# Delta attention: value work and key turns moved three passes behind the keys

## The edit

The projection weights lie in two tiles, query and key weights, and value and gate weights, with a DMA each. Value projection, value convolution, and the turning of the keys to tokens are done for pair n = it - 3 in pass `it`, the turning of the values for pair r = it - 4; the own gates follow pair n too. The gram is scaled directly behind its sums on VectorE. The inverse's left products stand behind the first half of the second value projection. Fewer token buffers are kept (k_tok 2 for 5, v_tok 2 for 4).

```diff
-    KEYS, TOKENS, VALUES, GRAMS, SCALES, HEADS = 5, 5, 4, 4, 8, 3
+    KEYS, TOKENS, VALUES, GRAMS, SCALES, HEADS = 5, 2, 2, 4, 8, 3
 TensorE, one pass:
-                    products(0, 0, 0, 1)
-                    if it % 2 == 0 and has(a - 1):
-                        norms(a // 2 - 1)
+                    k_products(0, 0, 1)
+                    if has(r):
+                        turn_v(r, 0)
+                    k_products(0, 2, 3)
...
+                    if it % 2 == 1 and has(a):
+                        norms(a // 2)
                     if has(r):
                         grow(r, 0)
...
-                        turn_v(a - 1, 0)
-                    products(0, 0, 2, 3)
-                    if has(r):
-                        recall(r, 1)
-                    products(1, 0, 0, 1)
...
+                    k_products(1, 0, 1)
+                    if has(r):
+                        turn_v(r, 1)
+                        recall(r, 1)
+                    k_products(1, 2, 3)
...
                         grow(r, 1)
                     if has(n):
                         own_scores(n)
-                        blocks_left(n)
-                    products(0, 1, 0, 1)
+                    v_products(0, 0, 1)
                     if has(r):
                         recall(r, 2)
-                    products(0, 1, 2, 3)
+                    v_products(0, 2, 3)
+                    if has(n):
+                        turn_k(n, 0)
+                    if has(r):
+                        grow(r, 2)
+                    if has(a):
+                        gram(a)
+                    v_products(1, 0, 1)
+                    if has(n):
+                        blocks_left(n)
+                    if has(r):
+                        recall(r, 3)
+                    v_products(1, 2, 3)
                     if has(n):
                         blocks_new(n)
...
+                        turn_k(n, 1)
                     if has(r):
                         grow(r, 3)
                     if has(n):
+                        own_turned(n)
+                    if has(a) and a % 2 == 0:
+                        own_queries(a // 2)
+                    if has(n) and n % 2 == 0:
+                        own_gates(n // 2)
+                    if has(n):
+                        products_forward(n)
                         products_backward(n)
...
                     if has(r):
                         outputs(r)
 VectorE, one pass:
                     if has(r):
                         carry(r, 0)
                         reaches(r, LAST)
+                    if 0 < a < PAIRS:
+                        taps_k(a, 0)
...
                         carry(r, 2)
                         reaches(r, 5)
+                    if has(n):
+                        turned_inverse(n)
                     if has(a):
                         gram_sums(a)
+                        scaled_gram(a)
                     if has(r):
                         remain(r, 3)
                         back(r, 4)
                     if has(n):
-                        own_weights(n)
-                    if has(a):
-                        scaled_gram(a)
+                        taps_v(n, 0)
+                    if has(n):
+                        taps_v(n, 1)
                     if has(r):
                         carry(r, 3)
                         reaches(r, 4)
-                    if has(a):
-                        conv_taps(a, 1, 1, "v")
+                    if has(n):
+                        own_weights(n)
                     if has(a) and a % 2 == 0:
                         taps_q(a // 2)
```

More of the change, by code:

```diff
@@ L1097, in delta_attention @@
     LAST = Q8 - 1
-    Q, K, V, Z = range(4)
+    Q, K = V, Z = range(2)
     HALO = OWN + TAPS - 1
@@ L1138, in delta_attention @@
             own_decays = sb("own_decays", [P, BP, H, OWN])
-            weights = two("weights", [P, KT, 4, P])
+            key_weights, value_weights = two("key_weights", [P, 2, KT, P]), two("value_weights", [P, 2, KT, P])
             conv = two("conv", [P, SEQ])
@@ L1182, in delta_attention @@
             backward_out = [bank[:, 2 * P:2 * P + 3 * OWN].rearrange("p (c n) -> p c n", c=3) for bank in (block_bank, own_bank)]
-            once_in, w_in = sem("once_in"), [sem(f"w_in{d}") for d in range(2)]
+            once_in = sem("once_in")
+            key_weights_in, value_weights_in = ([sem(f"{n}_weights_in{d}") for d in range(2)] for n in ("key", "value"))
             pe_pre = Steps(sem("pe_pre"), each("x_t", TILES) + ["ba", "turn_ba", "sums", "decays"])
@@ L1188, in delta_attention @@
             own_in = sem("own_in")
[L1190 to L1197, removed]
+            pe_keys, pe_values = Steps(sem("pe_keys"), each("k_", S)), Steps(sem("pe_values"), each("v_", S))
+            act_keys, act_values = (Steps(sem(f"act_{n}"), [f"{m}_{s}" for s in range(S) for m in ("tap", "silu")]) for n in ("keys", "values"))
+            dve_keys, dve_values = (Steps(sem(f"dve_{n}"), [f"tap{k}_{s}" for s in range(S) for k in (1, 2, 3)]) for n in ("keys", "values"))
+            pe_gram = Steps(sem("pe_gram"), ["gram"])
+            pe_turn_k, pe_turn_v = Steps(sem("pe_turn_k"), ["k0", "k1"]), Steps(sem("pe_turn_v"), ["v0", "v1"])
+            act_turn_k, act_turn_v = Steps(sem("act_turn_k"), ["k0", "k1"]), Steps(sem("act_turn_v"), ["v0", "v1"])
             dve_gram = Steps(sem("dve_gram"), ["masked", "sums", "eps", "inv", "scales", "n_t"])
@@ L1259, in _, with key_weights_of, value_weights_of @@
                     sp.dma_start(x_own[rows(b % S), b // S, :], x_tok[P - OWN:P, b * TPB + TPB - 1, :]).then_inc(own_in, 16)
-                def weights_of(h):
+                def key_weights_of(h):
                     if h >= 2:
[L1264 to L1267, removed]
+                        sp.wait_ge(*pe_keys.now(2 * (h - 2) + 1, "k_1"))
+                        sp.wait_ge(*pe_query.now(h - 2, "q"))
+                    sp.dma_start(key_weights[h % 2][:, :, :, :].rearrange("p j c n -> p (j c n)"), A["qkvz"][h][:, 0:2 * KT * P]) \
+                        .then_inc(key_weights_in[h % 2], 16)
+                def value_weights_of(h):
+                    if h >= 2:
+                        sp.wait_ge(*pe_values.now(2 * (h - 2) + 1, "v_1"))
+                        sp.wait_ge(*pe_gate.now(h - 2, "z"))
+                    sp.dma_start(value_weights[h % 2][:, :, :, :].rearrange("p j c n -> p (j c n)"), A["qkvz"][h][:, 2 * KT * P:4 * KT * P]) \
+                        .then_inc(value_weights_in[h % 2], 16)
                 def diagonal(ap, n):
@@ L1310, in _ @@
                 for h in range(2):
-                    weights_of(h)
+                    key_weights_of(h)
+                for h in range(2):
+                    value_weights_of(h)
                 for it in range(PAIRS + 2):
                     if it % 2 == 0 and 2 <= it // 2 + 1 < H:
-                        weights_of(it // 2 + 1)
+                        key_weights_of(it // 2 + 1)
+                    if it % 2 == 1 and 2 <= it // 2 < H:
+                        value_weights_of(it // 2)
                     if it % 2 == 1 and has(it - 3):
@@ L1323, in _ @@
                         inverse_of(it - 2)
-                sp.wait_ge(*pe_project[1].now(PAIRS - 1, "v"))
-                sp.wait_ge(*pe_query.now(H - 1, "z"))
+                sp.wait_ge(*pe_values.now(PAIRS - 1, "v_1"))
+                sp.wait_ge(*pe_gate.now(H - 1, "z"))
                 sp.dma_start(w_out, A["w_out"].rearrange("(h p) n -> p h n", p=P)).then_inc(w_out_in, 16)
@@ L1330, in _ @@
             def _(pe):
-                for e in (pe_pre, *pe_project, pe_turn, pe_blocks, pe_own, pe_product, pe_scan, pe_out, pe_query):
+                for e in (pe_pre, pe_keys, pe_values, pe_gram, pe_turn_k, pe_turn_v, pe_blocks, pe_own, pe_product, pe_scan, pe_out, pe_query, pe_gate):
                     pe.sem_inc(*e.start())
@@ L1375, in own_decay_sums, with bank_free @@
                     mm.then_inc(*pe_pre.step("decays"))
-                def project(i, s, n, steps):
+                def bank_free(it, s):
+                    pe.wait_ge(*dve_keys.now(min(it - 1, PAIRS - 1), f"tap3_{s}"))
+                    pe.wait_ge(*dve_values.now(it - 1 - SOLVED, f"tap3_{s}"))
+                    if s == 0:
+                        pe.wait_ge(*dve_query.now(min((it - 1) // 2, H - 1), "tap3"))
+                        pe.wait_ge(*act_gate.now((it - 1 - SOLVED) // 2, "z"))
@@ L1379, in project, with project_k @@
+                def project_k(i, s, steps):
                     h, b = at(i, s)
                     for c in steps:
[L1381 to L1387, removed]
@@ L1388, in project @@
-                        mm = pe.matmul(project_bank[s][:, :], weights[h % 2][:, c, K + n, :], x_t[:, c, b, :],
+                        if c == 0:
+                            pe.wait_ge(key_weights_in[h % 2], 16 * (h // 2 + 1))
+                            bank_free(i, s)
```

(96 more changed lines are left out.)

152 lines of the change are left out of this document (56 added, 96 removed).

## The program it belongs to

```python
def _L1_attn_ref(hidden_states, W_qkv, conv_w, W_z, W_b, W_a, dt_bias, A_log, norm_weight, W_out):
    # q, k, v: silu(conv4(hidden_states @ W_qkv)); beta = sigmoid(x @ W_b)
    # g = -exp(A_log) * softplus(x @ W_a + dt_bias); q and k are divided by their norms
    def step(S, inp):
        q_t, k_t, v_t, g_t, b_t = inp
        S = S * jnp.exp(g_t)[..., None, None]
        kv_mem = jnp.einsum('bhk,bhkv->bhv', k_t, S)
        delta = (v_t - kv_mem) * b_t[..., None]
        S = S + jnp.einsum('bhk,bhv->bhkv', k_t, delta)
        o_t = jnp.einsum('bhk,bhkv->bhv', q_t, S)
        return (S, o_t)
    ...
    z = (hidden_states @ W_z).reshape(Bs, Ts, H, DV)
    o = o * jax.nn.silu(z)
    var = jnp.mean(o * o, axis=-1, keepdims=True)
    o = o * lax.rsqrt(var + EPS) * norm_weight
    return o.reshape(Bs, Ts, VAL_DIM) @ W_out
```

## The kernel as it stood

| | |
|---|---|
| median of three runs | 2141.93 us |
| the profiled execution's own time | 2138.94 us |
| its span, slowest core | 2137.4 us (cores 2113.8 to 2137.4) |
| granted TensorE clock, by core | 0.913 to 0.921 of full |
| TensorE matmul busy | 1767.6 us, 83% of the span |
| VectorE busy | 1115.4 us, 52% |
| ScalarE busy | 809.3 us, 38% |
| GpSimd busy | 613.7 us, 29% |
| delta stage, first pass to last | about 838 to 1961 us |

### Its profile

How to read it: one execution, slowest core, us unless ns; L and a number is a source line. 1 busy time by engine, 2 the same in 40 slices (tenths; PEclk the granted TensorE clock), 3 DMA queues, 4 the chain that set the end, 5 groups by cost and what they waited for, 6 DMA issues and landing times. The chain is left out here.

```text
span 2137.4 us, 39723 instructions; the slowest of 8 cores (2113.8 to 2137.4 us)
## 1 busy us (share of the span) xinstructions
PE 1767.6 (83%) x12352; PEld 997.1 (47%) x12352; DVE 1115.4 (52%) x2419; ACT 809.3 (38%) x1661; POOL 613.7 (29%) x1325
## 2 busy tenths in 40 slices
PE   8999969888657766869998999999989998846874
PEld 3444424443323333435555555555555555535552
DVE  0554366677556662435655565555555554523136
ACT  1111126765646663324344443434344433412011
POOL 1101101111034441045433454533344533340000
PEclk9999979998888997889999999999999999955987
DMA  8000015100000001011111111111101111122700
GB/s 224 20 20 1 0 47 170 40 31 31 16 9 1 1 1 53 5 40 45 40 43 46 25 33 46 41 43 44 39 19 46 44 41 24 26 89 63 219 0 10
DMA packets 140637, 92.75 MB, mean 43 GB/s; under 512 B 109968, under 2 KB 119312, under 8 KB 137104
## 3 DMA queue, kind: packets, MB, share of 16 engines
q1 hardware_dynamic: 138704, 80.50, 14.4%
q10 hardware_dynamic: 1728, 9.71, 1.5%
HBM read 80.75 MB, written 8.91 MB: 42 GB/s over the span
## 5 line engine op out<-in xcount | busy, mean ns | idle before, releaser
L1388 PE MATMUL bank<-da_x_t,da_weights 128*128 128x512 f32 x1024 | 520.2, 634 | 28.0 <-DVE da_conv_q L1983 23.1
L1915 DVE SCALAR_TENSOR_TENSOR da_conv<-bank,da_taps,da_conv 128x511 f32<-128x511 f32 (+2 forms) x384 | 286.8, 747 | 131.8 <-ACT da_conv L1655 104.8
L1388 PEld LDWEIGHTS bank<-da_x_t,da_weights 128*128 128x128 f32 x1024 | 181.2, 196 | 181.6 <-issue 172.2
L1839 POOL TENSOR_TENSOR da_outer_product<-da_blocks_inv,da_blocks_in 128x126 f32<-128x126 f32 (+22 forms) x496 | 174.0, 351 | 194.2 <-DMA da_blocks_in<-da_grams 125.4
L1843 POOL TENSOR_TENSOR da_blocks_inv<-da_blocks_inv,da_outer_product 128x126 f32<-128x126 f32 (+22 forms) x496 | 183.5, 370 | 75.1 <-POOL da_outer_product L1839 6.1
L1812 POOL TENSOR_TENSOR da_roots<-da_eps_sums,columns 128x8 f32<-128x8 f32 x32 | 52.4, 1639 | 331.3 <-DVE da_eps_sums L1938 331.3
L1655 ACT ACTIVATE da_conv<-bank,da_taps 128x512 f32<-128x512 f32 x128 | 87.9, 686 | 95.1 <-PE bank L1388 95.1
L542 ACT ACTIVATE xa_probs<-bank,xa_neg_max 128x512 f32<-128x512 f32 x128 | 87.0, 684 | 79.3 <-DVE xa_neg_max L626 76.5
L626 DVE TENSOR_REDUCE xa_neg_max<-bank 128x1 f32<-128x512 f32 x128 | 82.3, 685 | 64.8 <-PE bank L463 64.7
L2002 DVE SCALAR_TENSOR_TENSOR da_state<-da_state,da_decay_end,bank 128x128 f32<-128x128 f32 x192 | 57.3, 339 | 95.4 <-PE bank L1495 95.4
L473 PE MATMUL bank<-squares,xa_probs 128*128 128x128 f32 x512 | 75.7, 293 | 34.2 <-DVE xa_probs_t L638 30.7
(11 more groups left out here) (346 smaller groups left out, 3320.2 us busy)
## 6 DMA issues: line engine op xcount, KB each, us to landing
da_weights<-qkvz_dram SPq DMA_DIRECT2D x16, 1024.0 KB, 6.1
da_blocks_in<-da_grams SPq DMA_DIRECT2D x32, 256.0 KB, 4.0
raw<-gate_t_dram ACTq DMA_DIRECT2D x4, 1408.0 KB, 14.8
x_tok<-x_dram SPq DMA_DIRECT2D x1, 4096.0 KB, 26.5
xa_ctx_tok<-ctx_dram SPq DMA_DIRECT2D x16, 256.0 KB, 2.9
xa_ctx_t<-ctx_tiles_dram SPq DMA_DIRECT2D x16, 256.0 KB, 2.7
da_grams<-x_tok SPq DMA_DIRECT2D x128, 32.0 KB, 1.7
da_inverses<-da_blocks_inv SPq DMA_DIRECT2D x32, 128.0 KB, 3.0
```

Source lines behind the costliest of these rows:

```text
L1388: mm = pe.matmul(project_bank[s][:, :], weights[h % 2][:, c, K + n, :], x_t[:, c, b, :], start=c == 0, stop=c == KT - 1)
L1839: pool.tensor_tensor(product, blocks_inv[:, below, j:j + 1].to_broadcast(shape), blocks_in[:, j:j + 1, 0:j].to_broadcast(shape), ALU.mult) \
L1915: dve.scalar_tensor_tensor(conv[s][:, k:SEQ], project_bank[s][:, 0:SEQ - k], taps[:, h, (K + n) * TAPS + 3 - k:(K + n) * TAPS + 4 - k], co ...
```

## On the chip

The kernel now needs 0.83% more time.

The changed kernel takes 2161.28 us (median of six runs, 2154.99 to 2232.51) against 2140.48 us before in the same session (2138.28 to 2148.98). The ratio is 1.0083 with a 95% interval of 1.0056 to 1.0109, so it is slower by 0.8%, where 2090 us had been predicted.

What follows compares the result with a forecast made beforehand. TensorE was taken to bound the steady part of the delta stage. Gains of 35 us (steady passes), 12 us (head) and 5 us (tail), 52 us in sum, took 2141.9 us to 2090 us, range 2055 to 2135 us.

Steps and rivals of the forecast that it cites:

- the steady passes: Delta stage, 29 passes: 2.4 us of waits won, new wait of about 1.2 us a pass; net 35 us won.
- the three old waits: TensorE's waits for scaled gram (15.7 us), turned inverse (16.8) and query convolution (12.0) in 600 us lose their cause.
- A new wait of 1.2 us a pass on the own weights: Late value convolutions on VectorE precede the own weights that the backward product needs: about 1.2 us a pass lost.
- The clock: TensorE's granted clock in the steady passes: the prediction gave it no term and no size.
- Head: Passes 1 and 2 lose half their projections, the first inverse holds pass 3; 12 of about 25 us remain won.
- Tail: Value work fills the 20.35 us wait but makes passes 32 to 34 longer; 5 us won.
- The way to the other side: Late value convolutions cost 3 us in each of 29 passes, 87 us against 69 + 17 won; 2150 us; slower 0.08.

Runs made afterwards that it cites:

- the first filler: The changed kernel with 16 small matmuls (128 x 128 by 124 columns, result unused) before TensorE's wait ahead of the turned own scores; ratio 1.0081 to the kernel before.

## Looking back

### Why the prediction was wrong

Predicted were 2090 us; measured were 2161 us, 0.8% slower than before. The main cause, outright: the change replaced three sorts of waits of TensorE by one of 2.36 us in every pass, 42.4 us in 600 us of the trace where there had been 44.5 us. So hardly any of the waiting was won, and TensorE's clock fell to 1.2 GHz behind 13 of the 18 new waits, where it had fallen behind 5 waits before. Passes took 32.98 us instead of 31.87. With 2.27 us of useless matmuls put into that wait, and nothing else changed, the clock stayed at 2.4 GHz, a pass took 31.51 us, and the kernel came to 0.987 of the one before instead of 1.008. The parts of the sum, predicted: 35 us won in the steady passes, 12 in the first passes and 5 in the last, 52 us together. Measured on the slowest cores: 30.0 us lost, 21.2 won and 14.7 lost, 23.5 us lost together.

- **That the three old waits lose their cause (69 us over 29 passes)** was right. TensorE's waits for the turned inverse (16.8 us), the scaled gram (15.7 us) and the query convolution (12.0 us) are gone from 1100 to 1700 us.
- **A new wait of 1.2 us a pass on the own weights, half of what is won: this step failed**, in size and in place. The wait measured 2.36 us, and it stood earlier, at the product of the turned own scores instead of the backward product: ScalarE's copy of the new blocks is queued behind a silu that waits for the late value taps. I had read VectorE's order for who waits behind the moved taps and not ScalarE's. The wait that I had named was there too, hidden behind the first: with ScalarE's copy moved ahead alone, TensorE waited 2.38 us a pass for the own weights and the kernel hardly moved (1.001 of before). Only with the copy and VectorE's own weights both moved ahead did it take 0.976 of before (interval 0.955 to 0.996).
- **The clock had no term in the sum, and no reason was given for leaving it out: this step failed too.** Before, the granted clock of the steady part was 0.98 to 0.99, after 0.94 to 0.97. The new wait is no longer than the old ones in sum. The average pass took 32.98 us, and 31.51 us with the wait filled and the clock up, so the falls cost 1.5 us a pass. Steady passes together: 35 us predicted as won, 30 us lost.
- **Head, the passes up to the first inverse: 12 us predicted as won, 21.2 us measured.** That the first inverse would hold pass 3 was right (11.45 us of waiting), but a wait of 15.05 us for it had stood there before already. The gram of pass 1 came 13.6 us earlier (884.69 for 898.29 us) and the first product with the inverse 16.9 us earlier (937.87 for 954.74 us), so the shorter passes ahead of it were nearly all gain.
- **Tail, the last passes: 5 us won predicted, 14.7 us lost measured.** The old wait of 20.35 us went, as said. But passes 32 to 34 took 17.7, 39.8 and 20.4 us before, 77.9 in sum with that wait and 57.5 without it, and take 29.5, 29.4 and 29.7 us now, 88.6 in sum. So the value work made the three passes 31.1 us longer, 20.35 us of which the old wait gave back. That is 10.7 us of the 14.7; the other 4.0 us lie mostly in the longer rest of pass 31 behind its gram (13.1 us to the last output product before, 16.8 us after), with the new wait and the fall of the clock in it. How the 31.1 us divide into work, new waits of TensorE (1.59 us a pass for the copy, 1.83 and 2.21 us for the own weights in two of the passes) and the clock was not tested.
- **The way to the other side** that I had named was late value convolutions that delay own weights, queries and state updates by 3 us a pass, against 2.4 us won there, so 0.6 us a pass net; I gave a slower kernel a chance of 0.08. Measured were 1.1 us a pass net. The late value convolutions were indeed at the root, but the delay reached TensorE through ScalarE's copy first, and the clock, whose falls cost 1.5 us a pass, was not in it.

All this is reckoned on the slowest core of each kernel. Over all eight cores the steady passes took 31.5 to 32.0 us before and 32.5 to 33.0 us after, so they tell the same.

### What to carry to other kernels

When work is moved later in the order of one engine, follow it through the orders of all engines: what else stands behind its consumer in that queue, and who waits for that? Waits of equal sum aren't equal: in the kernel before none of 29 waits of 0.7 to 1.2 us had a fall of TensorE's clock behind it, and of the changed kernel's 18 waits of 2.25 to 2.6 us 13 had. A short wait is not safe for all that: in the kernel with the copy and the own weights moved ahead, the fastest here, the clock fell once on one core behind two waits of 1.17 and 0.54 us that lie 2 us apart. Before reordering for real, fill a suspected wait with useless matmuls of its length; if the kernel gets faster, the clock is part of the price. Here the better orders, which took the wait away, brought more than the filling (30.73 us a pass against 31.51).

### What the runs showed of the hardware that I had not expected

- Added work made the kernel faster: 9 matmuls of 128 x 128 by 124 columns a pass (2.27 us) took it from 1.008 to 0.987 of the time before.
- Equal waits had unequal ends: behind waits of 2.25 us the same gate product took 1.97 us in one pass and 3.68 us in another; behind waits of 1.59 us (with the gram's scaling moved behind the first value taps) it took 1.97 and 2.91 us.
- A float32 matmul of 128 x 128 by 124 columns took 3.83 / 16 = 0.24 us on average, where the gates' products, 128 x 64 by 128 columns and issued in pairs for the two halves of the output's partitions, took 1.97 / 16 = 0.12 us each on average; I had sized the first filler by the second. The trace shows each of these matmuls as two records (x32 for 16).
